# Sharing the low part of each attention step by columns between VectorE and GpSimd

### What does this kernel compute?

```python
z = x + layernorm(x)                        # x: (1, 2048, 512)
y = rmsnorm(layernorm(x)) * rms_w
q, k, v = split(y @ w_in.T)                 # 32 query heads, 8 key/value heads, width 64
q, k = rope(q), rope(k)
attn = softmax(where(causal, q @ k.T * 64 ** -0.5, -inf))
x = z + (attn @ v) @ w_out.T                # z holds x and the layer norm
x = x + ffn(layernorm(x))                   # ffn(x) = (silu(x @ U) * (x @ G)) @ W_down; U, G, W_down ternary
```

### What was edited?

Each step's low part is cut by columns: the first nine sixteenths of its valid columns (288 of 512) go to VectorE, the rest (224 of 512) to GpSimd. TensorE waits for both before it uses a step. VectorE does its part two slots behind the scores in place of three (LOW_LAG).

```diff
-LOW_LAG = 3
+LOW_LAG = 2
...
-POOL_STEPS = [i for i in range(STEPS) if (i % 9 % 2 == 1 or i % 9 == 8 if i < FIRST_STEP[13] else i % 2)]
-DVE_STEPS = [i for i in range(STEPS) if i not in POOL_STEPS]
-DVE_HEAD, POOL_HEAD = (sum(i < HEAD for i in steps) for steps in (DVE_STEPS, POOL_STEPS))
+DVE_SHARE = 288
...
+        def low_columns(i):
+
+            u, j = step_of(i)
+            r = first_query_tile(u // HG, j) * P
+            return r, r + (CHUNK - r) * DVE_SHARE // CHUNK
...
-                    wait_low(pe, g, i)
+                    pe.wait_ge(low_dve, g * STEPS + i + 1)
+                    pe.wait_ge(low_pool, g * STEPS + i + 1)
...
                 def low_part(i, ahead=0):
-                    u, j = step_of(i)
-                    r = first_query_tile(u // HG, j)
-                    cols = slice(r * P, CHUNK)
+                    cols = slice(*low_columns(i))
                     dve.wait_ge(exp_done, (g + ahead) * STEPS + i + 1 + EXP_AHEAD)
...
-                    if slot(part, n - LOW_LAG)[0] in DVE_STEPS[DVE_HEAD:]:
-                        low_part(slot(part, n - LOW_LAG)[0])
+                    step = slot(part, n - LOW_LAG)[0]
+                    if step is not None and step >= HEAD:
+                        low_part(step)
...
-                for i in DVE_STEPS[:DVE_HEAD]:
+                for i in range(HEAD):
                     low_part(i, ahead=int(part is SLOTS))
...
                 def low_part(i, ahead=0):
-                    u, j = step_of(i)
-                    r = first_query_tile(u // HG, j)
-                    cols = slice(r * P, CHUNK)
+                    cols = slice(low_columns(i)[1], CHUNK)
                     pool.wait_ge(exp_done, (g + ahead) * STEPS + i + 1 + EXP_AHEAD)
...
-                        if step in POOL_STEPS[POOL_HEAD:]:
+                        if step >= HEAD:
                             low_part(step)
...
-                for i in POOL_STEPS[:POOL_HEAD]:
+                for i in range(HEAD):
                     low_part(i, ahead=int(part is SLOTS))
```

### Where does the old version spend its time?

One profiled execution on the slowest core, in us unless ns is written; L12 is line 12 of the kernel. 1 busy time (PEld: TensorE's weight loads), 2 busy tenths in 40 slices (PEclk: granted clock), 3 DMA queues, 4 the chain that ended last, 5 costly groups with the idle time before them and its releaser, 6 DMA issues. The chain is left out here.

```text
span 2457.0 us, 56599 instructions
## 1 busy us (share of the span) xinstructions
PE 2181.9 (89%) x19111; PEld 1347.6 (55%) x19111; DVE 1703.8 (69%) x3246; ACT 1134.8 (46%) x2276; POOL 1544.8 (63%) x1627
## 2 busy tenths in 40 slices
PE   2699989988998998899889889989997889999998
PEld 1365655655565656556655555656565444444443
DVE  8389768867885896789588768968985666322221
ACT  3255555554555555555555555555554333111110
POOL 5587777777777877677787767778773333112211
PEclk9899999999999999999999999999998999999999
DMA  5200000001000000100000000000003544000000
GB/s 167 89 10 10 10 23 19 10 2 32 10 10 23 19 10 2 33 10 10 23 11 10 10 24 19 10 11 23 11 10 112 164 158 125 1 18 4 13 17 18
DMA packets 48189, 79.36 MB, mean 32 GB/s; under 512 B 6560, under 2 KB 27808, under 8 KB 46368
## 3 DMA queue, kind: packets, MB, share of 16 engines
q1 hardware_dynamic: 47904, 75.70, 9.4%
HBM read 50.53 MB, written 25.17 MB: 31 GB/s over the span
## 5 line engine op out<-in xcount | busy, mean ns | idle before, releaser
L591 ACT ACTIVATE p<-a_ps 128x512 f32<-128x512 f32 (+3 forms) x1283 | 670.9, 534 | 324.7 <-PE a_ps L522 159.3
L678 DVE TENSOR_REDUCE mpart<-a_ps 128x1 f32<-128x512 f32 (+3 forms) x1288 | 737.6, 597 | 88.6 <-PE a_ps L507 73.4
L761 POOL TENSOR_TENSOR pl<-p 128x512 f16<-128x512 f32 (+3 forms) x689 | 689.7, 1015 | 167.1 <-ACT p L591 167.1
L537 PE MATMUL a_ps<-v,p 128*128 128x129 f16 x4352 | 556.1, 222 | 67.6 <-POOL pl L761 62.9
L504 PE MATMUL a_ps<-k_hl,q_hh 128*128 128x512 f16 (+3 forms) x1288 | 449.5, 351 | 84.1 <-DVE mpart L678 45.5
L539 PE MATMUL a_ps<-v,pl 128*128 128x65 f16 x4352 | 519.7, 194 | 0.0
L537 PEld LDWEIGHTS a_ps<-v,p 128*128 128x128 bf16 x4352 | 406.1, 98 | 196.3 <-POOL pl L761 93.9
L670 DVE TENSOR_TENSOR pl<-p 128x512 f16<-128x512 f32 (+3 forms) x594 | 470.3, 794 | 4.9 <-ACT p L591 3.1
L521 PE MATMUL a_ps<-q_hh,k_hl 128*128 128x512 f16 (+3 forms) x1283 | 450.2, 351 | 2.1 <-ACT p L591 1.5
L522 PE MATMUL a_ps<-q_lm,k_h 128*128 128x512 f16 (+3 forms) x1283 | 448.7, 350 | 0.0
L539 PEld LDWEIGHTS a_ps<-v,pl 128*128 128x128 f16 x4352 | 396.4, 99 | 88.4 <-issue 2.8
(11 more groups left out here) (109 smaller groups left out, 3412.7 us busy)
## 6 DMA issues: line engine op xcount, KB each, us to landing
attn_scratch<-onorm SPq DMA_DIRECT2D x32, 512.0 KB, 2.9
p_att<-attn_scratch SPq DMA_DIRECT2D x64, 256.0 KB, 3.4
raw<-ffn_t SPq DMA_DIRECT2D x12, 1024.0 KB, 6.5
wraw<-w_in_t SPq DMA_DIRECT2D x9, 768.0 KB, 6.3
resid_scratch<-xin SPq DMA_DIRECT2D x4, 1024.0 KB, 4.3
raw<-w_out_t SPq DMA_DIRECT2D x1, 4096.0 KB, 15.1
x<-resid_scratch SPq DMA_DIRECT2D x4, 1024.0 KB, 7.2
out<-x SPq DMA_DIRECT2D x16, 256.0 KB, 2.0
```

The costliest lines, as they stand in the source:

```text
L537: nc.tensor.matmul(o, p_high[:, i % RING, t * P:(t + 1) * P], v[:, par, j, 0:VU], start=(j == 0 and t % 2 == 0), stop=False, skip_group_ch ...
L591: nc.scalar.activation(p32[:, i % RING, r * P:CHUNK], sbank(i)[:, r * P:CHUNK], ACT.Exp, scale=SCALE).then_inc(exp_done, 1)
L678: nc.vector.reduce_max(mpart[:, u % 2, t, kk:kk + 1], side_bank(part, ("piece", ahead, u, i))[:, 0:width], AX.X)\
L761: nc.gpsimd.tensor_tensor(pl[:, i % RING, cols], p32[:, i % RING, cols], p_high[:, i % RING, cols], ALU.subtract).then_inc(low_pool, 1)
```

### How fast was the old version?

| | before |
|---|---|
| time, median of 3 | 2457.53 us (2453.98 to 2462.76) |
| the profiled execution: time, span | 2458.78 us, 2457.0 us |
| granted TensorE clock, share of full | 0.978 |
| TensorE busy | 2181.9 us (89%) |
| VectorE busy | 1703.8 us (69%), 3,246 instructions |
| GpSimd busy | 1544.8 us (63%), 1,627 instructions |
| ScalarE busy | 1134.8 us (46%) |

### What did the forecast say?

TensorE sets the pace in attention, waiting for GpSimd's low parts and VectorE. Shorter waits for GpSimd (-25) and longer waits for the reductions (+60) sum to +35 us: 2490 us, range 2430 to 2555.

### Did it help?

Slower: a run takes 1.4% more time than it did.

| | before | after |
|---|---|---|
| time, median of 4 | 2458.5 us (2453.98 to 2462.76) | 2493.32 us (2490.73 to 2498.31) |
| span of the profiled execution | 2457.0 us | 2492.0 us |
| granted TensorE clock | 0.978 | 0.984 |
| TensorE busy | 2181.9 us | 2179.3 us |
| VectorE busy | 1703.8 us | 1854.1 us |

The ratio is 1.0144, 95% interval 1.012 to 1.0169: 35 us slower. TensorE's own work is the same to 3 us, so the time went into its waits. All of it lies in attention: the first load of the output projection's input was issued at 1876.0 us before and at 1911.7 us after, and from there to the end it takes 581 and 580 us.

A forecast was written before the change was run, and what follows sets the result against it.

The forecast's parts named there:

- The limit on the gain: Attention: better sharing can return at most some 60 us, TensorE's 62 us of waits for GpSimd's low parts, unless VectorE's waits shrink too.
- the forecast 20 to 30: Attention: 20 to 30 us of TensorE's 62 us of waits for GpSimd return, half-size pieces being done about 0.5 us sooner.
- The waits for the reductions: Attention stretches without projections: score banks are released late, so TensorE's 42 us of waits double or triple, 60 us more.
- VectorE's 288-column part: Low parts on VectorE: 288 columns cost about 610 ns, from a slope of 1.2 ns a column.
- VectorE's additional work: Attention: low parts take 673 us or more against 470, some 200 us of work; VectorE goes from 80% to about 91% busy.
- GpSimd's 224-column part: Low parts on GpSimd: 224 columns cost some 650 ns, about 800 us in all against 690.
- Its additional work: Attention: GpSimd gains some 110 us of work from its low parts.
- The columns to be subtracted stay the same: Low parts in attention: the columns stay the same; the change adds instructions, about 1,283 on each engine for 594 and 689.
- The two engines holding each other up: Low parts in attention: VectorE and GpSimd delay each other, more often once both split every step; no separate size given.
- The instance given for it: Timeline before: a 128-column VectorE low part took 0.94 us during GpSimd's subtraction, a 512-wide one 0.67 us beside idle GpSimd.

### Why was the prediction right, and which of its steps missed?

The forecast was 2490 us and slower; the kernel took 2493.32 us against 2458.5, a ratio of 1.0144 (1.012 to 1.0169).

The main cause: sharing every step occupies VectorE for longer, and TensorE already had to wait for VectorE. Its low parts take 715 us in place of 470, partly because GpSimd holds them up; its reductions of the row maxima come later, and TensorE's waits for the score banks that these release go from 58 to 116 us. GpSimd's low parts are ready earlier and give back 24 us. The difference, 34 us, is close to the 35 us measured. Most of the growth has one place: waits for a reduction that ended within 1 us after the end of GpSimd's rope sum (the last and longest instruction of a rope, 1.6 us) came to 7.5 us before and 51 after, 44 of the 58 us. VectorE now has a low part in every step, a rope sum holds it up, and the reduction queued behind it comes late. Three runs show from both sides that a late VectorE is what costs the time. With whole steps as before and 680 memsets that feed nothing added on VectorE (221 us) the kernel took 2528.93 us, its waits for the reductions at 97 us. With steps shared as after and the reductions narrowed from 512 to 320 columns it took 2409.7 us, those waits at 33 us. With VectorE's lag put back from two slots to three it took 2498.41 us, so the order isn't the cause.

Point by point:

- The limit on the gain, some 60 us of waits for GpSimd: held. 62.9 us before, 39.1 after, and the 24 us that came back lie in the forecast 20 to 30; the waits also became fewer (48 to 32) and shorter (the longest 3.4 to 1.5 us).
- The waits for the reductions, 42 us in attention by the row that the prediction used, said to double or triple and to cost 60 us: on that row they went from 42 to 71, on all rows of the reductions over the whole kernel from 58 to 116, a cost of 58. The size was right and the place was wrong, so here luck helped. The prediction had them grow in stretches without projections, where a reduction of 0.68 us and a low part of 0.6 would fill the mean step of 1.28 us. Undisturbed, the starts of a reduction, the low part and the next reduction lie 0.60 and 0.37 us apart (1317.37, 1317.97 and 1318.34 in the kernel after), 0.97 us a step, since the durations overlap and the 0.6 us is a mean that holds waiting. What grew is beside rope: 44 us right behind its sums, some 15 everywhere else.
- VectorE's 288-column part, said to take 610 ns: 616. But the reason behind it was wrong. It drew a line through two means, 883 and 418 ns, that both hold waiting. Undisturbed, 288 columns take 445 ns, with some 0.15 us per instruction and 1.0 ns a column; the rest is waiting for GpSimd.
- VectorE's additional work, said to be some 200 us and its share 91%: the low parts grew by 245 us (the prediction's own line of 1.2 ns a column, summed over the four widths, gives 718 us in all where it wrote 673), but the measured share is 1387 of 1600 us, 87%, since profiled durations overlap and other instructions got shorter: its busy time rose by 150 us in all.
- GpSimd's 224-column part, said to take 650 ns: 708. A line through the two means the prediction quotes, 639 ns for 128 columns and 829 for 384, gives 710. Its additional work of some 110 us was 92, because its narrower diagonal parts cost less than the means of before said (445 ns for 112 columns).
- "The columns to be subtracted stay the same": true of the sum, but it hid a term. VectorE's share rose from 46.9 to 56.25%, 52,224 columns or some 52 us. The prediction's total covered this without naming it, and so it could not say which half of the change costs. Sharing at the old 46.9% took 2484.71 us, whole steps at 56.4% took 2483.09: each alone costs most of the whole, and the two don't add up.
- The two engines holding each other up "more often" because both split every step: half right. With GpSimd's low parts left out altogether VectorE's 288-column parts still took 584 ns on average. The long meetings are with GpSimd's other work, its rope sum above all: one low part that began 0.04 us after it lasted 1.81 us in place of 0.45, until 0.30 us after the sum's end. VectorE now has a low part in every step, so it meets that work more often: beyond undisturbed durations its low parts hold some 205 us after (897 of 445 ns, 129 each of 370 and 300, 128 of 220 come to 514 of the 719 us that the shapes sum to) and some 115 before (425 of 675, 48 of 545, 81 of 410 and 40 of 280 ns come to 357 of 471). By the GpSimd instruction that each low part overlapped most, this excess beside rope sums grew from 10 to 65 us, beside rope's products from 32 to 39, and beside GpSimd's low parts from 66 to 92.
- The instance given for it, a 128-column part of 0.94 us beside GpSimd's subtraction against a 512-column one of 0.67 us "beside an idle GpSimd": the first was read rightly, the second only in part. GpSimd began its sum of the outputs 0.31 us into that part (1292.57 against 1292.26), and there it was GpSimd that was held up: 0.86 us, against a median of 0.64 over the 128 such sums.

That such a part gets nowhere while GpSimd's instruction runs, and the other way round, is what the traces show (1.81 us in place of 0.45; on GpSimd 0.86 in place of 0.64). The Trainium skill, "SBUF — State Buffer", section "SBUF: two separate sides", describes it as an exclusive lock on a port pair that the two engines share, held for a whole instruction, and taken by a VectorE instruction with two SBUF inputs against a GpSimd instruction that reads SBUF. The trace agrees: the low part that took 1.81 us reads two SBUF operands, while 183 reductions over 512 columns of PSUM that ran wholly beside one GpSimd instruction kept their mean of 677 ns.

What stays open: how the 35 us divide between the moved columns, the per-instruction cost and the meetings. The first two don't add up, and no run took the meetings away or moved the rope sums; that 44 us of waits lie right behind these sums is read from the traces. Why 66 low parts were held up by over 0.5 us beside the 136 rope sums after, and only 8 before, wasn't tested either.

### What carries over to other kernels?

Halving each piece of work to get an even share pays its fixed cost twice, here 0.15 us of profiled duration on VectorE per low part, of which some 0.07 keep it from its next instruction. It also puts a piece beside every instruction of the other engine, the longest ones included. Before sharing, ask which engine's *other* work the pacing engine waits for: here the piece that was shared had slack of its own, and what came late was the reduction queued behind it. A mean duration of an instruction that can be held up by another engine isn't its cost; look for its shortest repeated value in the timeline, and count the rest as waiting, which goes elsewhere when the work is moved.

### What did the runs show of the hardware that was not expected?

- The mean length of VectorE's low parts hardly depends on whether GpSimd does low parts too (616 against 584 ns for 288 columns). With them, 92 of some 210 us of excess lay beside GpSimd's low parts and 65 beside rope sums; without them the rope sums alone held 105 us. The waiting moved to the longest instruction that was left.
- The 320-column f32 memsets on VectorE took 325 ns, shortest, median and longest alike, in all 680 cases, 319 of them wholly beside a GpSimd instruction: these, which only write, never had to wait for it.
- With 221 us of memsets on VectorE the kernel lost 72 us, of which TensorE's own busy time is 29 us, at a granted clock of 0.965 against 0.978 in the profile of before. How much of the loss the clock makes isn't shown: the four executions with memsets had 0.965, 0.976, 0.967 and 0.968, and the one at 0.976 was the longest, 2532.61 us. In the kernel after the profile's clock was 0.984 although TensorE waited for longer than before, but the executions of one kernel differ as much (0.974 to 0.984 after, 0.968 to 0.981 before), so these traces give no rule for it.
